# Attention and top-2 expert layer on one core: key and query projections as three half-precision products, with transfers, tail and first expert step in another order

## The edit

Quads 1 to 15 have their key and query projections made of three float16 products with float32 accumulation (high weight with high x, high weight with low x, low weight with high x); ScalarE and VectorE split x of each quad one step ahead, and the weights once. At the start, x of quad 1 comes earlier, the token-major x later, the rows of the first tile are spread ahead of all others, the first query projection goes to a bank of its own, and waits that only repeat earlier ones are left out. In the loop x is fetched at the end of a quad's transfers, for the quad three on. At the end, tile 63 is projected a step earlier through pC, two more batches are of the urgent kind, and their root is taken ahead of the step's scatters. Expert 0 always gets at least one step, so that step 0 is expert 0 from row 0, and its weights and rows are loaded without the table.

```diff
@@ -35,7 +35,7 @@
 BATCH_SIZES = [8] * 5 + [4] * 4 + [2] * 4
-URGENT, QUICK = 4, 6
+URGENT, QUICK = 6, 6
 BATCH_START = [sum(BATCH_SIZES[:k]) for k in range(len(BATCH_SIZES))]
@@ -128,6 +129,8 @@
         Wq, Wk = (sb(n, [P, D]) for n in ("Wq", "Wk"))
+        w16 = sb("w16", [P, 2, 2, D], FP16)
+        x16 = sb("x16", [P, 2, QS], FP16)
         Wvg = sb("Wvg", [P, YW])
@@ -385,6 +391,12 @@
                 step(s)
+        def q_rows(g):
+            return pC[:, :] if g else pS[:, 1, :]
+
+        def projected(t):
+            return pM[:, 0:YW] if t < TILES - 1 else pC[:, 0:YW]
+
         def turned_rows(s):
@@ -393,17 +405,22 @@
         def _(sp):
-            def load_x(g):
+            def load_turned(g):
                 if 0 <= g < QUADS:
...
                     sp.dma_start(xT[:, g % 3, :], xT_in_dram[:, g * QS:(g + 1) * QS]).then_inc(xT_in[g % 3], 16)
+
+            def load_x(g):
+                if g > 1:
+                    load_turned(g)
+                if 0 <= g < QUADS:
                     sp.dma_start(Y[:, g * QT:(g + 1) * QT, 0:D], xt_dram[:, g * QT:(g + 1) * QT, :]).then_inc(y_in[g % 3], 16)
...
                 sp.dma_start(w[:, :], d.rearrange("(a b) -> a b", b=1)).then_inc(proj_in, 16)
-            load_x(0)
+            load_turned(0)
             sp.dma_start(ident[:, :], c_ident).then_inc(consts_in, 16)
@@ -413,16 +430,24 @@
             sp.dma_start(bo_row[:, :], bo.rearrange("(a b) -> a b", a=1)).then_inc(consts_in, 16)
+            load_turned(1)
+
+            def first_rows():
+                sp.wait_ge(k_split, 1)
+                sp.wait_ge(km_zero[0], 1)
+                for part, have in enumerate((0, 0, 1)):
+                    r = MR + part * GL * HD
+                    sp.dma_start(KM[r:r + HD, 0, 0, :, WINDOW:WINDOW + P], k_nat[0:GH * HD, 0, have, 0:P]).then_inc(km_first, 16)
+                sp.wait_ge(q_split, 1)
+                for part, have in enumerate((0, 1, 0)):
+                    r = MR + part * GL * HD
+                    sp.dma_start(Q4[r:r + GL * HD, 0, :, 0:P], q_nat[:, 0, have, 0:P]).then_inc(q4_first, 16)
             def spread_k(g):
...
                     reach(sp, scores_full, 2 * QT * (g - 1))
-                    if g == 0:
-                        for part, have in enumerate((0, 0, 1)):
-                            r = MR + part * GL * HD
-                            sp.dma_start(KM[r:r + HD, 0, 0, :, WINDOW:WINDOW + P], k_nat[0:GH * HD, 0, have, 0:P]).then_inc(km_first, 16)
                     c = 0 if g else P
@@ -434,10 +459,6 @@
                     reach(sp, scores_full, 2 * QT * (g - 1))
-                    if g == 0:
-                        for part, have in enumerate((0, 1, 0)):
-                            r = MR + part * GL * HD
-                            sp.dma_start(Q4[r:r + GL * HD, 0, :, 0:P], q_nat[:, 0, have, 0:P]).then_inc(q4_first, 16)
                     c = 0 if g else P
@@ -464,28 +485,31 @@
                 sp.dma_start(vwin[p, 0:WINDOW, :], padrow[0:WINDOW, :, :].rearrange("t n c -> t (n c)")[:, 0:2 * VC]).then_inc(vpad_out, 16)
-            spread_k(0)
-            spread_q(0)
+            first_rows()
             sp.wait_ge(vpad_out, 32)
...
             spread_v(0, 0)
+            spread_k(0)
+            spread_q(0)
+            gather_v(0, 0)
+            load_x(0)
             load_x(1)
-            gather_v(0, 0)
             spread_v(0, 1)
             gather_v(0, 1)
+            load_x(2)
             for g in range(QUADS):
...
                 spread_v(g + 1, 0)
-                load_x(g + 2)
                 gather_v(g + 1, 0)
...
                         sp.dma_start(wall_words[:, e, n * F:(n + 1) * F], (w1, w2)[n][:, e, :]).then_inc(w_in[k], 16)
+                load_x(g + 3)
                 if g == 2:
@@ -494,14 +518,16 @@
                     sp.dma_start(xs[NE * REGION:NE * REGION + NT, :].rearrange("(n p) c -> p n c", p=P), padrow[:, :, :]).then_inc(tail_out, 16)
+            sp.wait_ge(b1_in, 16)
+            sp.wait_ge(w_lo, 2 * NE)
+            sp.wait_ge(b2_done, 3)
+            sp.wait_ge(scores_full, 2 * TILES)
+            sp.dma_start(wbuf32[:, 0, :], wall_words[:, 0, :]).then_inc(wb_in[0], 16)
+
             sp.wait_ge(pad_done, 1)
...
                 sp.dma_start(xs[bass.ds(row, NT), :].rearrange("(n p) c -> p n c", p=P), padrow[:, :, :]).then_inc(pads_out, 16)
-            sp.wait_ge(table_done, 1)
-            sp.wait_ge(b1_in, 16)
-            sp.wait_ge(w_lo, 2 * NE)
-            sp.wait_ge(b2_done, 3)
             def load_rows(s):
@@ -516,13 +542,14 @@
                     sp.dma_start(wbuf32[:, s % WBUFS, :], wall_words[:, bass.ds(e, 1), :].rearrange("p a c -> p (a c)")).then_inc(wb_in[s % WBUFS], 16)
-            load_weights(0)
-            load_weights(1)
             for n in range(BODY):
...
             sp.wait_ge(tail_out, 16)
-            for s in range(3):
+            sp.dma_start(xg[:, 0, :, :], xs[0:NT, :].rearrange("(n p) c -> p n c", p=P)).then_inc(xg_in[0], 16)
+            sp.wait_ge(table_done, 1)
+            load_weights(1)
+            for s in range(1, 3):
                 load_rows(s)
@@ -593,20 +620,18 @@
                                                  Y[:, t, 0:ROW], None).then_inc(rows_out[t % BODY], 16)
-            def roots(s):
+            def roots(s, hurry):
                 for k in range(len(BATCHES)):
-                    if ready(k) == s:
+                    if ready(k) == s and urgent(k) == hurry:
                         root_of(k)
             for s in range(LAST):
-                if not live(s):
-                    roots(s)
+                roots(s, True)
                 for k, (t0, size) in enumerate(BATCHES):
...
                             dispatch(t0 + n, k, s)
-                if live(s):
-                    roots(s)
+                roots(s, False)
             def scatter(j):
@@ -667,7 +692,7 @@
                     reach(act, q4_in[p], 16 * 3 * (g // 2))
-                    nc.scalar.activation(q_nat[:, p, 0, :], pC[:, :], ACT.Identity, bias=qb[:, :]).then_inc(q_hi, 1)
+                    nc.scalar.activation(q_nat[:, p, 0, :], q_rows(g), ACT.Identity, bias=qb[:, :]).then_inc(q_hi, 1)
                 else:
@@ -676,6 +701,17 @@
                     nc.scalar.copy(Y[:, g * QT + n:g * QT + n + 2, D:YW], both[:, :, D:YW]).then_inc(v_done, 1)
+
+            def weights_high():
+                for i, w in enumerate((Wk, Wq)):
+                    act.wait_ge(proj_scaled, 4)
+                    nc.scalar.mul(w16[:, i, 0, :], w[:, :], 1 / XUP).then_inc(w16_hi, 1)
+
+            def x_high(g):
+                if 1 <= g < QUADS:
+                    act.wait_ge(xT_in[g % 3], 16 * (g // 3 + 1))
+                    act.wait_ge(q_full, g)
+                    nc.scalar.mul(x16[:, 0, :], xT[:, g % 3, :], XUP).then_inc(x16_hi, 1)
             def turned():
@@ -722,11 +758,15 @@
                 split_of(s)
-                if s == FIRST:
+                if s == FIRST + 1:
                     spread_k_upper()
-                if s == FIRST + 1:
+                if s == FIRST + 2:
                     spread_k_rest()
                 exps(s, 1)
+                if s == FIRST + 3:
+                    weights_high()
+                if s % QT == 3:
+                    x_high(s // QT + 2)
                 split_high(s)
@@ -842,7 +882,7 @@
                     reach(dve, proj_full, t + 1)
-                    nc.vector.tensor_tensor(Y[:, t, :], m_out, Y[:, t, :], ALU.add).then_inc(r1_done, 1)
+                    nc.vector.tensor_tensor(Y[:, t, :], projected(t), Y[:, t, :], ALU.add).then_inc(r1_done, 1)
             def row_max(t, a):
@@ -880,8 +920,20 @@
                     reach(dve, q_hi, g + 1)
-                    nc.vector.scalar_tensor_tensor(out=q_nat[:, p, 1, :], in0=pC[:, :], scalar=qb[:, :], in1=q_nat[:, p, 0, :],
+                    nc.vector.scalar_tensor_tensor(out=q_nat[:, p, 1, :], in0=q_rows(g), scalar=qb[:, :], in1=q_nat[:, p, 0, :],
                                                    op0=ALU.add, op1=ALU.subtract).then_inc(q_split, 1)
+
+            def weights_low():
+                for i, w in enumerate((Wk, Wq)):
+                    dve.wait_ge(w16_hi, i + 1)
+                    nc.vector.scalar_tensor_tensor(out=w16[:, i, 1, :], in0=w[:, :], scalar=1 / XUP, in1=w16[:, i, 0, :],
+                                                   op0=ALU.mult, op1=ALU.subtract).then_inc(w16_lo, 1)
+
+            def x_low(g):
+                if 1 <= g < QUADS:
+                    dve.wait_ge(x16_hi, g)
+                    nc.vector.scalar_tensor_tensor(out=x16[:, 1, :], in0=xT[:, g % 3, :], scalar=XUP, in1=x16[:, 0, :],
+                                                   op0=ALU.mult, op1=ALU.subtract).then_inc(x16_lo, 1)
             def weight_low(s):
@@ -961,23 +1013,37 @@
                         reach(dve, rank_full, k + 1)
-                residual(s - 3)
+                if s <= TILES + 1:
+                    residual(s - 3)
```

(89 more changed lines are left out.)

## What the kernel has to compute

```python
q = (x @ Wq + bq).reshape(B, S, H, hd).transpose(0, 2, 1, 3)
k = (x @ Wk + bk).reshape(B, S, H, hd).transpose(0, 2, 1, 3)
v = (x @ Wv + bv).reshape(B, S, H, hd).transpose(0, 2, 1, 3)
scores = jnp.einsum('bhqd,bhkd->bhqk', q, k) * scale
allowed = (j <= i) & (i - j < WINDOW)
attn = jax.nn.softmax(jnp.where(allowed, scores, NEG_INF), axis=-1)
x = layernorm(x + einsum('bhqk,bhkd->bhqd', attn, v) @ Wo + bo)
top_w, top_idx = jax.lax.top_k(x @ gate_w, 2)          # softmax over the two
h = gelu(einsum('td,edf->tef', x, w1) + b1)
y = einsum('tef,efd->ted', h, w2) + b2
out = layernorm(x + einsum('ted,te->td', y, combine))
```

## The kernel as it stood

| what | value |
|---|---|
| time, median of 3 (lowest to highest) | 751.76 us (749.73 to 754.67) |
| profiled execution: its time, its span | 753.02 us, 751.2 us |
| busy share of the span: TensorE, VectorE, ScalarE, GpSimd | 81%, 64%, 51%, 46% |
| 75 to 125 us: TensorE, VectorE, ScalarE busy, granted clock | 44.37, 33.62, 28.49 of 50 us, 1.00 |
| 275 to 325 us: the same | 42.15, 29.03, 21.34 of 50 us, 0.83 |
| 325 to 375 us: the same | 39.87, 30.36, 20.97 of 50 us, 0.82 |
| 375 to 400 us: the same | 16.81, 15.03, 7.16 of 25 us, 0.64 |

### One profiled run, no edit

One profiled execution on the slowest core, in us unless ns is written; L12 is line 12 of the kernel. 1 busy time (PEld: TensorE's weight loads), 2 busy tenths in 40 slices (PEclk: granted clock), 3 DMA queues, 4 the chain that ended last, 5 costly groups with the idle time before them and its releaser, 6 DMA issues.

```text
span 751.2 us, 26343 instructions
## 1 busy us (share of the span) xinstructions
PE 610.2 (81%) x10193; PEld 438.9 (58%) x10193; DVE 481.5 (64%) x1462; ACT 382.2 (51%) x918; POOL 344.8 (46%) x354
## 2 busy tenths in 40 slices
PE   4989989898888988788771698888888888883895
PEld 2556556565555655455450587778777778772332
DVE  6555756656676775464758476776767676771664
ACT  3556645555655554344330455556464646561476
POOL 9100043343433535444446065565555555566574
PEclk9999999999999998878865699999999999997898
DMA  4777676787776686354203666666666666651794
GB/s 98 130 145 129 125 153 137 165 149 124 130 131 145 150 150 141 83 135 93 71 31 101 230 223 211 233 218 219 223 220 225 215 225 218 220 202 54 243 270 123
DMA packets 126817, 121.90 MB, mean 162 GB/s; under 512 B 46865, under 2 KB 105300, under 8 KB 126694
## 3 DMA queue, kind: packets, MB, share of 16 engines
q1 hardware_dynamic: 116374, 102.28, 52.4%
q0 software_dynamic: 8640, 17.06, 8.1%
q10 hardware_dynamic: 1680, 0.87, 0.6%
HBM read 40.68 MB, written 28.12 MB: 92 GB/s over the span
## 4 chain that ended last, share of the span: by engine, by line
PE 44%; SPq 21%; issue 13%; another core or an unknown queue 7%; POOL 6%; DMA 4%; DVE 2%; ACT 1%; POOLq 0%; ACTq 0%; DVEq 0%
PE pT L1167 10%; PE pO L1185 9%; PE pS L1157 6%; SPq L515 6%; SPq L511 5%; SPq L518 4%; PE pS L1173 4%; SPq L508 4%; PE pC L1118 3%; PE pM L1196 2%; PE pC L1108 2%; PE pC L1111 2%; POOL area L628 2%; POOL area L634 2%
## 5 line engine op out<-in xcount | busy, mean ns | idle before, releaser
L593 POOL DMA_INDIRECT xs<-Y,pos x128 | 123.8, 968 | 195.7 <-PE pS L1157 155.8
L619 POOL DMA_INDIRECT zs<-E,dst x142 | 149.5, 1053 | 129.6 <-ACT E L753 99.8
L697 ACT COPY PT<-pT 128x512 f32<-128x512 f32 x128 | 74.8, 585 | 107.8 <-PE pT L1167 95.7
L1276 PE MATMUL pO<-area 128*128 128x128 f16 x1704 | 114.4, 219 | 12.3 <-issue 12.2
L1276 PEld LDWEIGHTS pO<-area 128*128 128x128 f16 x1704 | 101.8, 98 | 18.4 <-issue 17.5
L1185 PEld LDWEIGHTS pO<-VB,PT 128*32 128x32 f32 x4096 | 58.3, 115 | 86.2 <-issue 76.9
L1185 PE MATMUL pO<-VB,PT 128*32 128x18 f32 x4096 | 78.5, 190 | 30.6 <-issue 24.1
L851 DVE TENSOR_REDUCE nmax<-pS 128x8 bf16<-128x512 f32 x128 | 87.4, 684 | 22.6 <-PE pS L1157 22.3
L1167 PE MATMUL pT<-ident,E 128*128 128x128 f32 x512 | 91.9, 306 | 0.9 <-issue 0.9
L1059 DVE SCALAR_TENSOR_TENSOR area<-VB,area 128x1024 f16<-128x1024 f32 x71 | 87.0, 1225 | 2.4
L1057 DVE TENSOR_SCALAR area<-VB 128x1024 f16<-128x1024 f32 x71 | 54.2, 763 | 46.9 <-ACT VB L764 46.8
(11 more groups left out here) (182 smaller groups left out, 1043.1 us busy)
## 6 DMA issues: line engine op xcount, KB each, us to landing
area<-wall SPq DMA_DIRECT2D x71, 546.0 KB
E<-xs SPq DMA_DIRECT2D x71, 132.0 KB
VB<-vwin SPq DMA_DIRECT2D x64, 144.0 KB
area<-zs SPq DMA_DIRECT2D x16, 512.0 KB, 4.6
area<-k_nat SPq DMA_DIRECT2D x90, 64.0 KB
Q<-q_nat SPq DMA_DIRECT2D x45, 128.0 KB
vwin<-v_nat SPq DMA_DIRECT2D x32, 144.0 KB
xT<-xT_in_dram SPq DMA_DIRECT2D x16, 256.0 KB
```

The lines of the kernel that those rows point to most:

```text
L593: nc.gpsimd.indirect_dma_start(xs, bass.IndirectOffsetOnAxis(ap=pos[:, c, t:t + 1], axis=0), Y[:, t, 0:ROW], None).then_inc(rows_out[t % B ...
L619: nc.gpsimd.indirect_dma_start(zs, bass.IndirectOffsetOnAxis(ap=dst[:, u, n:n + 1], axis=0), zrow[:, v, n, :], None, bounds_check=TOPK * T ...
L1276: last = nc.tensor.matmul(o, hp[:, v, c, n * P:(n + 1) * P], wts2[:, part, c, :], start=False, stop=(c == FC - 1 and part == 0 and hp is Hl))
```

## Expected

The prediction took TensorE to set the pace in attention. It summed 8 (projections) + 4.5 (end of attention) + 1 (first expert step) + 1 (start), about 14 us less: 737.5 us, between 727 and 750.

## On the chip

Change in run time: +1.4%.

The changed kernel took 763.3 us (median of 10, 759.15 to 768.41) where the kernel before took 752.79 us beside it (749.46 to 757.08): a ratio of 1.0135, 95% interval 1.0099 to 1.0170. Run again later it took 760.02 us, ratio 1.0082 (1.0036 to 1.0129). It is slower by about 1%. The forecast was 737.5 us.

What follows compares the result with a forecast made beforehand.

Steps and rivals of the forecast that it cites:

- TensorE sets the pace; about a third of the gain is lost, 8 us remain: Attention loop: half-precision projections rid TensorE of 12.6 us; ScalarE and VectorE have slack for the split passes; 8 us remain.
- Urgent batches and tile 63 moved up give 4 to 5 us: End of attention: two scatters go ahead of the last stretch, tile 63's root no longer waits behind scatters; 4 to 5 us.
- The first expert step without table reads gives 1 us: Start of the experts: loading the first step without table reads was to save about 1 us.
- At the start 1 us remains: Kernel start: the 4.70 us value-window wait goes under key and query spreading; two more transfers precede quad 1; 1 us remains.
- The strongest way to the other side: Attention: a less busy TensorE gets the low clock over longer stretches, giving 762 us; chance 0.06 for slower.

## Afterwards

### Why the prediction was wrong

**The main cause: two parts that hurt together, at the end of attention.** About 14 us less were forecast; the changed kernel is about 1% slower (ratios of 1.0135 and 1.0082 in two measurements), 9.4 us in the profiled executions. Of these 9.4 us, 6.0 come between tile 53 and the first expert step, from the two more urgent batches and the new tail (tile 63 projected a step earlier, its root ahead of the scatters, the first expert step loaded early). An urgent batch is one whose rows are ranked and scattered a step sooner. The same stretch in the eleven profiled runs, of the changed kernel twice and of nine others:

| tail | urgent batches | tile 53 to the first expert step, us | the 32 value products in front of the last exponential, us |
|---|---|---|---|
| as before | four | 109.9 (the kernel before), 110.3 | 0.45, 0.45 |
| as before | six | 111.1, 109.8 | 1.26, 0.44 |
| new | four | 111.9 | 0.63 |
| new | six | 115.8 (the changed kernel), 113.9, 115.2, 116.1, 116.3, 116.5 | 5.4 to 5.6 in all six |

Either part alone costs about 2 us at most, both together 4 to 6.6 us (the least, 113.9 us, with the projections in float32). The times agree: with the two batches put back alone the changed kernel took 755.67 us, a ratio of 1.0037 (1.0011 to 1.0064), and with the tail put back alone 755.95 us, 1.0035 (0.9998 to 1.0073). The other 3.4 us of the 9.4 are 1.5 by tile 12, 2.8 from there to tile 53, which is within what that stretch varies between traces of the same kernel, and 0.9 won back in the experts. With the projections in float32 again, all else changed, the kernel took 756.33 us, 1.0042 (1.0008 to 1.0075), so these have a share too. The forecast missed by some 10 us at the tail and by 8 us or more at the projections.

**"TensorE sets the pace; about a third of the gain is lost, 8 us remain": wrong.** The price of a projection was nearly right, 1.06 us before and 0.76 us after, a saving of 0.30 us where 0.42 was forecast. But in the 200 us from 75 to 275 us TensorE's busy time fell by 5.8 us and its idle time rose by the same, and no tile in that stretch came sooner. From tile 12 to tile 53 the three traces with float32 products took 234.2 to 236.4 us, the seven with three products each 232.8 to 239.5 us. With the products alone put into the kernel before it took 756.90 us against 752.37, a ratio of 1.0038 (0.9997 to 1.0078), and in its trace that was lost ahead of tile 12, not in the loop. The step that failed is that ScalarE and VectorE have slack in a step, and its conclusion that only a third of the gain is lost. The shares of busy time were right and said nothing about the place in the order. The split passes stand at the end of every fourth step; VectorE waited there for ScalarE's pass (24.6 us in 15 waits), and soon behind its own pass came the row maximum that TensorE's shift product needs. TensorE stood idle ahead of that product for 5 to 11 us in all in the seven traces that have this order, the one with a single product among them, and for 0, 0 and 1.9 us in the three with float32. With ScalarE's pass a step earlier and nothing else changed it was 0.4 us, and the ratio 1.0035 (1.0004 to 1.0065). That this wait is there and goes is shown. That it is what ate the gain is likely only: TensorE's idle time as a whole fell by just 1.5 of 28.9 us, and the ratio, from another chip, overlaps one of the two of the changed kernel. With two of the three products left out, 13 us of TensorE's work, only 4 to 5 us were won: an engine busy for nearly 90% of the time was not one whose time counts in full.

**"Urgent batches and tile 63 moved up give 4 to 5 us": wrong.** The forecast counted only what the urgent class takes away behind the last tile. It did not count what it puts between tiles 53 and 57: four more scatters in that stretch, a granted clock of 0.78 instead of 0.82, and 32.8 to 35.1 us instead of 28.4 to 30.0. With the old tail nearly all of this comes back, 1.5 us by tile 61 and about 2.5 us behind it. Six urgent batches alone made the kernel before slower by the times, 755.62 us, a ratio of 1.0046 (1.0006 to 1.0086), though its trace has only 1.2 us more in the stretch from tile 53 to the first expert step. With the new tail the saving behind tile 61 is gone. Five scatters then run in a row beside the value products of tile 62, and the early load of the first expert's weights starts there too. The chain of waits of the changed kernel there:

```profile
394.59 0.26 PE pO L1272 x12
394.85 0.47 issue
395.32 0.26 PE pO L1272 x5
395.58 0.48 issue
396.06 0.25 PE pO L1272 x4
396.31 0.48 issue
396.79 0.30 PE pO L1272 x4
397.09 0.44 issue
```

Thirty-two products that took 0.56 us undisturbed in the trace before (at 379.50 us, at the lower clock) took 5.4 us. The last exponential of tile 63, which by the program needs only the shift product ahead of them (it ended at 394.59 us), began at 399.71 us: ScalarE stood idle for 5.58 us before it, and the profile does not show why. All six traces with both parts have this stop; in the other five the products took 0.44 to 1.26 us. From tile 61 to the last exponential of tile 63 these six took 19.9 to 20.9 us, every other pairing 16.7 to 19.0 us. The weight load did not begin it: TensorE's first stop starts at 394.85 us, and the load is issued at 395.08 us. Whether the row of scatters does, and why both engines stand, was not tried.

**"The first expert step without table reads gives 1 us": wrong.** From the count of rows to the first high half of the hidden layer it is 20.6 us after 20.4. The rows of step 0 did come sooner: ScalarE took the first high half of them 13.3 us behind the count, before the change 14.8 us. But in program order the first product stands behind the turning of the rows of step 2, and these still wait for the table.

**"At the start 1 us remains": wrong by the traces.** Tile 0 began 1.7 us earlier, tile 4 3.0 us later and tile 12 1.5 us later. In all nine traces that fetch the transposed x of quad 1 early tile 4 began at 44.9 to 46.2 us, in the two that do not at 42.2 and 42.5 us; this transfer, which the products' split needs, cost more than was put down for it. The new order of the other transfers is no cause: with the old order put back the kernel was no faster (762.63 us, ratio 1.0177, 1.0127 to 1.0227), and tile 12 began at 85.8 us instead of 82. What the start as a whole is worth in the total was not measured alone.

**The strongest way to the other side** was put at the clock, granted less over longer stretches for want of work, and it is not ruled out as a part. The mean granted clock of an execution was 0.925 and 0.923 for the changed kernel in its two measurements (medians), and 0.935 for the kernel before beside the second. Among 31 executions of the kernel before 0.01 less goes with about 4 us more. It is not the main cause: the profiled execution of the changed kernel had a higher mean clock than that of the kernel before (0.936 and 0.929) and still took 9.4 us more, and with the urgent batches or the tail put back the time fell to within 0.4% while the clock stayed at 0.924 and 0.923. Over 275 to 375 us, where the prediction looked for it, the mean is 0.83 in both traces. A chance of 0.06 for slower was far too small for a change of four parts of which three add instructions or waits to an engine that works in order.

### What to carry to other kernels

When several changes come together, take each back alone, and then compare the same stretch in all the traces: here the times only said that three undoings each helped, while the stretch from tile 53 to the experts showed that two of the parts cost about 2 us at most each and 4 to 6.6 us together. In a software-pipelined loop, before work moves from the busiest engine to ones with slack, find what stands next in the order of the receiving engine: a pass placed ahead of an operation that the busiest engine needs, or one that waits there for a third engine, costs its wait and not its share. Put the producer of such a pass a step ahead, so that no in-order engine stops for it.

### What the runs showed of the hardware

A float32 product of 128 x 128 weights with 512 columns took 1.06 us in the chain and a half-precision one 0.22, a ratio of 4.8. The first of the three half-precision products took 0.32 us there, so 0.10 us of such a figure can belong to what stands ahead of it. The Trainium skill, page "FP8 and Floating Point Precision", section "TensorE Precision Notes", has float32 as four passes through the array; four passes of 0.22 would be 0.88 us by estimate, so the trace agrees on most of it and has about 0.2 us more.

TensorE's idle stretches without any visible releaser stand beside GpSimd's scatters, in both kernels. In the trace before, between tiles 44 and 63, 31 of its 33 idle stretches over 0.25 us touch a scatter or the 0.3 us behind one, while these cover half of that time; between tiles 4 and 44 it is 26 of 33 in 35% of the time. Most are 0.4 to 0.5 us long and recur after four or five small products. That they go together is shown, why is not: no run took the scatters away. The Trainium skill, page "Runtime: NRT & Kernel Launch", section "Instruction fetch mechanics", calls the fetching of the next block of instructions mostly hidden; no run here shows whether these stops are such fetches.

One chip was slower than the others for the same kernel: the kernel before took 763.31 us there (median of 17), 753.49 and 752.37 us on two others. Only ratios measured side by side could be compared.
